# Another place for each operation in its engine's order, in the attention stage of a fused attention and mixture-of-experts kernel

### What is the reference?

```python
# x (8,256,128), ctx (8,64,128), 16 heads of 8, 8 experts, top 2, capacity 320
def xattn(xn, mem):
    q = xn @ Wq
    k, v = split(concat((mem, xn), axis=1) @ Wkv)          # 64 + 256 keys
    dots = einsum('bhid,bhjd->bhij', q, k) * scale         # per head
    dots = where(j > i + 64, -inf, dots)
    out = softmax(dots) @ v
    return out @ Wout + bout
def ffn(xn):
    gate_logits = xn @ Wg + bg
    top_v, top_i = top_k(gate_logits, 2)
    # place of each token in its expert's queue: running count over all tokens
    # gather into (8, 320, 128); out = (silu(d @ W1) * (d @ W2)) @ W3; weighted sum back
x = x + tanh(g_xattn) * xattn(layernorm(x), ctx)
x = x + tanh(g_ffn) * ffn(layernorm(x))
```

### What does the change do?

No operation is added, removed or resized. The AT_... constants get other values, and the four steps of S1, maxima, S2 and exponentials are placed one by one and no longer four slots apart. The late batches 6 and 7 keep their own places for TOP, E01, POS, DEST and SENT.

```diff
@@ -280,33 +280,33 @@
 
 
         SL = 16
-        AT_S1 = -2 * SL
-        AT_MAX = -2 * SL + 2
-        AT_SPLIT = -SL
-        AT_MT = -SL + 3
-        AT_MROW = -SL + 4
-        AT_S2 = 0
-        AT_EXP = 1
-        AT_SEL = (7, 15)
-        AT_PV = tuple(SL + 5 + 2 * i for i in range(5))
-        AT_OTS = SL + 15
-        AT_OT = 2 * SL + 1
-        AT_INV = 2 * SL + 3
-        AT_NORM = 2 * SL + 4
-        AT_ATTT = 2 * SL + 6
-        AT_ATTC = 2 * SL + 8
-        AT_PROJ = 2 * SL + 10
-        AT_X1 = 2 * SL + 12
-        AT_STAT = (2 * SL + 13, 2 * SL + 15)
-        AT_RSTD = 2 * SL + 15
-        AT_H2T = 3 * SL + 6
-        AT_H2C = 3 * SL + 8
-        AT_LG = 3 * SL + 10
-        AT_TOP = (3 * SL + 12, 3 * SL + 13, 3 * SL + 15, 4 * SL, 4 * SL + 1, 4 * SL + 3, 4 * SL + 5, 4 * SL + 6)
-        AT_E01 = 4 * SL + 4
-        AT_POS = 4 * SL + 13
-        AT_DEST = (4 * SL + 8, 4 * SL + 15, 5 * SL, 5 * SL + 1, 5 * SL + 2)
-        AT_SENT = (5 * SL + 8, 5 * SL + 10, 5 * SL + 16, 5 * SL + 18)
+        AT_S1 = (-32, -28, -24, -21)
+        AT_MAX = (-28, -27, -23, -18)
+        AT_SPLIT = -16
+        AT_MT = -13
+        AT_MROW = -11
+        AT_S2 = (0, 4, 8, 11)
+        AT_EXP = (2, 7, 10, 15)
+        AT_SEL = (1, 14)
+        AT_PV = (21, 22, 25, 27, 29)
+        AT_OTS = 31
+        AT_OT = 34
+        AT_INV = 34
+        AT_NORM = 35
+        AT_ATTT = 39
+        AT_ATTC = 41
+        AT_PROJ = 41
+        AT_X1 = 44
+        AT_STAT = (49, 49)
+        AT_RSTD = 49
+        AT_H2T = 58
+        AT_H2C = 59
+        AT_LG = 60
+        AT_TOP = (63, 63, 65, 65, 67, 72, 73, 79)
+        AT_E01 = 70
+        AT_POS = 78
+        AT_DEST = (70, 79, 80, 81, 82)
+        AT_SENT = (93, 95, 101, 103)
 
 
         LATE = B - 2
@@ -719,7 +719,7 @@
             for tick in range(-1, UNITS + 7):
                 for slot in range(SL):
                     for p in range(UP):
-                        if (U := due(tick, slot, AT_EXP + 4 * p)) in EVERY:
+                        if (U := due(tick, slot, AT_EXP[p])) in EVERY:
                             exponentials(U, p)
                     if (U := due(tick, slot, AT_MROW)) in EVERY:
                         maxima_row(U)
@@ -962,7 +962,7 @@
                     nc.vector.scalar_tensor_tensor(dest[:, b % 2, :], slotf[:, :], -1.0, over[:, :], ALU.add, ALU.add
                                                    ).then_inc(dest_ready, 1)
 
-            for tick in range(-2, UNITS + 7):
+            for tick in range(-4, UNITS + 7):
                 for slot in range(SL):
                     if tick == -1 and slot == 13:
 
@@ -972,7 +972,7 @@
                         if (U := due(tick, slot, AT_SPLIT + step)) in EVERY:
                             split_maxima(U, step)
                     for p in range(UP):
-                        if (U := due(tick, slot, AT_MAX + 4 * p)) in EVERY:
+                        if (U := due(tick, slot, AT_MAX[p])) in EVERY:
                             maxima(U, p)
                     if (U := due(tick, slot, AT_INV)) in EVERY:
                         invert(U)
@@ -1263,16 +1263,16 @@
                 pe.wait_ge(rk_done, B)
                 nc.tensor.matmul(PS[:, 5, 0:E], mean[:, :], wgs[:, :], start=True, stop=True).then_inc(wg_mean, 1)
 
-            for tick in range(-2, UNITS + 7):
+            for tick in range(-4, UNITS + 7):
                 for slot in range(SL):
                     if tick == -1 and slot == 10:
                         gate_means()
                     for p in range(UP):
-                        if (U := due(tick, slot, AT_S2 + 4 * p)) in EVERY:
+                        if (U := due(tick, slot, AT_S2[p])) in EVERY:
                             scores_t(U, p)
-                        if (U := due(tick, slot, AT_S1 + 4 * p)) in EVERY:
+                        if (U := due(tick, slot, AT_S1[p])) in EVERY:
                             scores(U, p)
-                    if tick <= 1 and slot % 4 == 0:
+                    if -2 <= tick <= 1 and slot % 4 == 0:
 
                         if tick == -2 and slot == 0:
                             pe.wait_ge(v_done, B)
```

### What did one profiled run look like?

The page is one execution under the profiler, slowest core; times in us unless marked ns, Lnnn a source line. Parts: engine busy times, 40 slices in busy tenths (PEclk is TensorE's granted clock), DMA queues, the critical chain, the costliest instruction groups (busy, mean ns, idle before and its releaser), DMA issues.

```text
span 279.5 us, 6452 instructions
## 1 busy us (share of the span) xinstructions
PE 230.9 (83%) x2422; PEld 139.4 (50%) x2422; DVE 181.7 (65%) x629; ACT 121.8 (44%) x215; POOL 150.8 (54%) x205
## 2 busy tenths in 40 slices
PE   1788898999888797887978989678999999999930
PEld 1566443555444454444544433343466777776720
DVE  5688799898898897979979424541155454455410
ACT  6268517676656655565655663120133221233100
POOL 7758823564446655566464764556005535565562
PEclk9999999999999999999999999979999999999985
DMA  6244334853224143431100100010553545563220
GB/s 199 56 117 112 110 116 126 233 165 121 75 65 120 52 119 94 151 102 38 38 15 22 45 18 2 16 45 5 116 159 69 116 129 128 107 138 54 18 23 5
DMA packets 30078, 24.05 MB, mean 86 GB/s; under 512 B 3881, under 2 KB 27203, under 8 KB 30048
## 3 DMA queue, kind: packets, MB, share of 16 engines
q1 hardware_dynamic: 24560, 19.08, 24.0%
q0 software_dynamic: 4288, 3.98, 7.6%
q10 hardware_dynamic: 1200, 0.59, 0.7%
HBM read 9.34 MB, written 5.98 MB: 55 GB/s over the span
## 4 chain that ended last, share of the span: by engine, by line
PE 49%; DVE 26%; issue 8%; POOL 5%; DMA 4%; ACT 4%; POOLq 1%; SPq 1%; DVEq 0%; ACTq 0%
PE PS L1164 9%; PE PS L1338 8%; DVE mx L823 8%; PE PS L1325 6%; PE PS L1327 5%; PE PS L1147 4%; DVE mx L822 4%; PE PS L1230 3%; PE PS L1094 3%; PE PS L1215 2%; DMA xs<-in_x 2%; DVE work L850 2%; ACT pt L696 1%; PE PS L1315 1%; POOL out L637 1%
## 5 line engine op out<-in xcount | busy, mean ns | idle before, releaser
L696 ACT ACTIVATE pt<-PS 128x1024 f32<-128x1024 f32 x64 | 65.4, 1022 | 38.0 <-PE PS L1147 37.4
L637 POOL DMA_INDIRECT out<-kst x24 | 36.6, 1527 | 42.3 <-DVE kst L1026 27.4
L581 POOL TENSOR_SCALAR_AFFINE_SELECT pt<-pt 128x512 f32<-128x512 f32 x32 | 21.5, 672 | 57.2 <-ACT pt L696 57.1
L823 DVE TENSOR_REDUCE mx<-PS 128x2 f32<-128x640 f32 x64 | 52.1, 813 | 0.0
L1164 PE MATMUL PS<-pt,vp 128*32 128x256 f32 (+2 forms) x768 | 43.8, 318 | 0.1
L822 DVE TENSOR_REDUCE mx<-PS 128x2 f32<-128x384 f32 x64 | 35.3, 551 | 10.4 <-PE PS L1128 9.8
L602 POOL DMA_INDIRECT answers<-xs,dest x32 | 32.1, 1003 | 12.7 <-issue 7.3
L754 ACT ACTIVATE kst<-PS 128x320 f32<-128x320 f32 x32 | 14.0, 437 | 46.2 <-PE PS L1327 46.2
L1094 PE MATMUL PS<-ones 128*128 128x512 bf16 x112 | 31.6, 395 | 1.8 <-POOL pace L625 1.4
L1147 PE MATMUL PS<-qst,kst 64*128 64x256 bf16 (+2 forms) x384 | 25.3, 236 | 8.8 <-ACT pt L696 8.5
L996 DVE TENSOR_TENSOR kst<-PS,kst 128x320 f32<-128x320 f32 x32 | 15.7, 492 | 17.8 <-ACT kst L754 16.7
(11 more groups left out here) (134 smaller groups left out, 371.9 us busy)
## 6 DMA issues: line engine op xcount, KB each, us to landing
kp<-in_w SPq DMA_DIRECT2D x24, 256.0 KB, 2.9
kst<-kp SPq DMA_DIRECT2D x18, 160.0 KB, 2.8
qst<-qp SPq DMA_DIRECT2D x18, 128.0 KB, 2.9
answers<-blank POOLq DMA_DIRECT2D x4, 340.0 KB, 2.9
kst<-answers SPq DMA_DIRECT2D x8, 136.0 KB, 2.4
out<-xs SPq DMA_DIRECT2D x4, 256.0 KB
kst<-kp SPq DMA_DIRECT2D x12, 80.0 KB, 2.1
kst<-kst SPq DMA_DIRECT2D x3, 320.0 KB, 4.4
```

Of the source, the lines that this page charges most:

```text
L581: nc.gpsimd.affine_select(out=last, in_=last, compare_op=ALU.is_ge, fill=0.0, base=64, pattern=[[0, UP], [0, 2], [1, 64]], channel_multipl ...
L637: nc.gpsimd.indirect_dma_start(out=tokens, out_offset=bass.IndirectOffsetOnAxis(ap=ex[0:n, e, s, D:D + 1].bitcast(u32), axis=0), in_=yr[0: ...
L696: nc.scalar.activation(pt[:, U % 2, 2 * p:2 * p + 2, :], PS[:, 4:6, :], ACT.Exp, scale=SCALE).then_inc(exp_done, 1)
L823: nc.vector.tensor_reduce(mx[:, U % 2, 1, 2 * p:2 * p + 2], PS[:, a:a + 2, 192:512], axis=AX.X, op=ALU.max).then_inc(max_done, 1)
```

### What were the times without the change?

| | before |
|---|---|
| median time | 282.42 us |
| profiled execution, its own time | 281.28 us |
| span of its trace | 279.5 us |
| mean granted TensorE clock | 0.977 |
| TensorE matmul busy | 230.9 us, 83% |
| VectorE busy | 181.7 us, 65% |
| ScalarE busy | 121.8 us, 44% |
| GpSimd busy | 150.8 us, 54% |

### What did the forecast say?

The prediction saw no saturated engine, but a chain changing between VectorE and TensorE. It summed 282.4 - 4.4 (steady units) + 0.3 (drain) to about 278.3 us, range 273.5 to 282.8 us.

### Did it help?

Change in run time: -4.1%.

The kernel with the new places takes 270.41 us (median of 9 runs, 269.38 to 271.16), against 281.94 us for the kernel before beside it (10 runs). The ratio is 0.959, with a 95% interval of 0.9569 to 0.9612: 11.5 us faster. The forecast was 278.3 us, in a range of 273.5 to 282.8 us, so the direction was right and the size was not. Times and ratios here leave disturbed executions out, and a ratio can still differ a little from the quotient of two medians.

What follows compares the result with a forecast made beforehand.

Steps and rivals of the forecast that it cites:

- Where the limit is: From about 41 to 170 us no engine is saturated: VectorE busy 17.9 of 20 us, TensorE 16.9; the chain changes between them.
- The size of the gain for a unit: Steady units take 8.6 us, VectorE working 7.7 and waiting 0.9; about 0.4 us less for some 11 units, 4.4 us in all.
- The wait for the exponentials: TensorE's wait for the exponentials, 6.9 us, which the change was said not to take away.
- The reason on VectorE: VectorE no longer waits for gate logits (4.6 us in all) or for scores before a unit's first maxima (part of 7.2 us).
- the places of the token transposition and of the logits: Second token transposition (0.41 us) and logits (1.79 us) no longer precede the next step's scores, so a unit's last scores come earlier.
- The drain: Last token transposition and last logits each stand behind one more group of filler matmuls; 0.3 us added in the sum.
- The way to the other side: Division ahead of first maxima stalls VectorE if transposed values come late: 0.3 us a unit, about 285.5 us; slower-by-over-0.5% chance 0.13.

### Why was the prediction right in direction and far too small?

The main cause of the 11.5 us is the order of a few TensorE groups against the scores. With two moves alone, the second group of value products ahead of the batch's transposition and the last scores of a unit ahead of the fourth group of value products, and every other engine exactly as before, the kernel took 273.6 us against 281.3 us: two thirds of the gain. The first fills a wait for the division with work, the second fills the wait for the last exponential. Undoing only the second, with the first and the new orders of VectorE and GpSimd kept, cost 6 us (275.8 against 269.6 us; 5 us in the execution with the highest granted clock).

**Where the limit is: right.** The prediction said that no engine was saturated and that the chain passed between VectorE and TensorE. From 100 to 140 us TensorE was busy 16.9 of 20 us before and 18.4 after, VectorE 17.9 before and 18.1 to 18.6 after. The Trainium skill, in "Perfetto Trace Analysis", section "Identifying the Most-Contended Engine", advises to optimise the engine with the highest occupancy first; TensorE it judges by other measures than its busy share. By busy share that engine is VectorE here, at 90% in this stretch. Its new order alone gave nothing (281.5 us); the moves that paid were on TensorE, for which it waited.

**The size of the gain for a unit: this is the step that failed.** The prediction gave each of some 11 steady units 0.4 us of the 0.9 us that VectorE idled, with no measured ground for taking half. A batch of two units went from 17.15 to 15.60 us, 0.77 us a unit, although one batch of the profiled execution took 16.83 us in a stretch with a granted clock of 0.83; without it the mean is 15.19 us, or 0.98 us a unit. From the residual of batch 0 to that of batch 6 this makes 9.4 of the 9.8 us by which the trace is shorter. The time that two neighbours in the order cost returned in every unit.

The 7.7 us of VectorE's work in a unit, which bounded the gain at 0.9 us, did not hold either: without the slow stretch a unit took 7.6 us in all. Between the residuals of batches 1 and 5 VectorE was busy 7.6 us a unit before, 7.2 us after, and 7.3 us with the two moves on TensorE alone, with the same operations. What shrank is small operations: the subtraction in the choice of experts (L898) took 0.36 us on average before and 0.14 us after. Why is open.

**The wait for the exponentials: wrong.** The prediction left the 6.9 us of TensorE's wait for exponentials in place. They fell to 1.4 us. The next unit's first scores wait for the last exponential, and the fourth group of value products, done before ahead of the last scores, now runs in that wait. In ticks without logits the time from the last scores to the next first ones was 1.60 us before too, so that what was saved there is the 0.46 us ahead of the last scores. In ticks with logits the wait before was also longer because the exponential began 0.48 to 0.62 us after its scores had ended.

**The reason on VectorE: wrong.** The prediction gave the gain to VectorE no longer waiting for logits and for scores that were not ready. With all of VectorE's order put back, and the token transposition and the logits too, the kernel still took 270.4 us. The 4.6 us of waits for logits were one wait of 3.7 us at the end of the stage and 1.0 us for all of the steady part, so the loop could gain about 1 us from them, and that it did. The prediction also named the places of the token transposition and of the logits, which now stand behind the next scores; they gave nothing: with them put back it took 269.6 us. Their price was misread too: the prediction took 1.79 us of the chain for the logits, whose matmuls took 0.61 us.

**The drain: nothing in sum, where 0.3 us was added.** The prediction priced one more group of filler matmuls ahead of the last token transposition and the last logits. That cost was not isolated; with these operations at their old places the kernel took 0.85 us less (269.56 against 270.41 us). From the residual of batch 6 to the first transposition of the expert stage it is 30.7 us before and 30.6 us after. Inside this stretch the times moved a good deal: from the residual of batch 6 to that of batch 7 it is 14.05 us before and 12.09 us after, 2.0 us less. GpSimd's order makes this difference: with the two moves on TensorE it is 14.03 us when GpSimd has its old order and 11.38 us when it has the new one. With the old order four row sends follow each other, and the copy of the last values on ScalarE starts only when they are over. GpSimd and ScalarE with GpSimd's old order (the two moves alone):

```profile
165.12 1.06 POOL L602 DMA_INDIRECT answers<-xs,dest  x1 [0.28 <-issue]
166.49 0.97 POOL L602 DMA_INDIRECT answers<-xs,dest  x1 [0.30 <-issue]
167.77 0.98 POOL L602 DMA_INDIRECT answers<-xs,dest  x1 [0.30 <-issue]
169.06 0.98 POOL L602 DMA_INDIRECT answers<-xs,dest  x1 [0.30 <-issue]
```

```profile
171.04 0.37 ACT L707 COPY work<-PS 128x256 f32<-128x256 f32 x1 [2.70 <-remote]
```

The same with GpSimd's new order, VectorE's and ScalarE's being those of before:

```profile
162.57 1.06 POOL L602 DMA_INDIRECT answers<-xs,dest  x1 [0.29 <-issue]
163.94 0.97 POOL L602 DMA_INDIRECT answers<-xs,dest  x1 [0.30 <-issue]
168.43 0.98 POOL L602 DMA_INDIRECT answers<-xs,dest  x1 [3.51 <-DVE dest L962]
```

```profile
165.84 0.37 ACT L707 COPY work<-PS 128x256 f32<-128x256 f32 x1
```

In the second there are two sends and no idle time ahead of the copy. All of it is given back: from the last residual to the expert stage it is 16.4 us with GpSimd's old order and 19.8 us with the new one, so the 3.2 us between these two kernels (273.6 and 270.4 us) do not come from the drain; by batch 6 the residual is already 2.6 us earlier (158.5 against 161.1 us), and why is open. In the whole change four sends stand ahead of the last norm on GpSimd, which starts 2.4 us after its statistics end at 172.25 us (before, 0.1 us after). GpSimd in the kernel after:

```profile
173.59 0.98 POOL L602 DMA_INDIRECT answers<-xs,dest  x1 [0.30 <-issue]
174.63 0.19 POOL L589 TENSOR_SCALAR veps<-xs 128x2 f32<-128x2 f32 x1
```

So the last residual is 11.8 us earlier and the expert stage's first transposition only 10.0 us earlier (189.5 against 199.5 us).

**The way to the other side: did not happen.** The prediction feared that the division ahead of the first maxima would stall VectorE. It did not show as a loss: VectorE's new order in full cost nothing (269.6 us with it, 270.4 us without). But with its maxima and division in the old places and its small operations in the new ones the kernel took 275.7 us, against 270.4 us with all of it old and 269.6 us with all of it new. In the trace of the mixture TensorE waits 4.7 us for the division at the token transposition, a wait that neither whole order has from 70 to 170 us. Which pair of operations brings it about was not tried and stays open. So does what VectorE's new order does in the loop: beside the two TensorE moves it gave 2.4 us with GpSimd's old order, but 0.8 us with GpSimd's new one (2.6 and 1.2 us by the ratios).

### What carries over to other kernels?

When two busy engines hand work to each other in a loop, look at what stands on each queue between the last release and the next hand-over, and put first what another engine waits for; work that nobody waits for soon, as value products here, belongs behind it, into a wait that is there anyway. Moves on different engines belong in pairs: a later token transposition on TensorE with ScalarE's copy of it left in its old place cost 7 to 10 us and cancelled the gain (281.4 against 271.2 us). Before a wait's total is used in a sum, read how many waits it is and where they lie.

### What did the runs show of the hardware?

TensorE's results were often seen late by other engines about the time GpSimd sent rows. In the traces before and after, 27 times VectorE waited for the scores of a step and then began its maxima (L822). In 19 of them it began 0.04 to 0.05 us after the scores' last matmul ended. In the other 8 it began 0.61 to 1.42 us after, and in all of these 8 that end fell inside a row send of GpSimd; of the 19 one end (119.47 us, after) fell at the very start of a send and the others in none. TensorE, GpSimd and VectorE in the kernel after:

```profile
143.78 0.22 PE L1128 MATMUL PS<-maskb,halves 64*128 64x128 bf16 x2
```

```profile
142.29 1.00 POOL L602 DMA_INDIRECT answers<-xs,dest  x1 [0.17 <-issue]
143.59 0.98 POOL L602 DMA_INDIRECT answers<-xs,dest  x1 [0.30 <-issue]
```

```profile
145.14 0.56 DVE L822 TENSOR_REDUCE mx<-PS 128x2 f32<-128x384 f32 x1 [0.96 <-PE PS L1128]
```

The scores end at 144.00 us, the send at 144.57 us and the maxima begin at 145.14 us. The wait of 2.70 us ahead of ScalarE's copy at 171.04 us, behind four sends that end at 170.04 us, looks the same. The send's own interval is not the whole rule, though. ScalarE's waits for scores before an exponential (L696) in the same two traces ended 0.48 to 0.80 us late 7 times; in 3 of the 7 the scores ended inside a send, and in the other 4 up to 0.08 us after one. In 8 more the scores ended inside a send and the exponential began 0.04 to 0.05 us after, as at 107.56 us before, inside the send from 107.29 to 108.36 us. That the sends hold up the signal is inferred from where the events lie; no run took a send away to test it. The Trainium skill, in "Perfetto Trace Analysis", section "DMA Instruction — SWDGE (GPSIMD)", says that the profile's end of such an instruction is the end of making its descriptors and not of moving the data. The traces here cannot show which of the two the late signals go with; the maxima begin 0.57 us after the profile's end of the send.
